# The second layer's routing, moved out of its own stage into the attention

## The chip, the cores and the metric

The kernel runs on one core of a Trainium2 chip. The time is device time in microseconds (us) for one execution of the whole program; three executions of the kernel before gave 1161.24, 1163.33 and 1164.51 us. The core has five instruction queues that run side by side and wait for each other by semaphores: TensorE (PE; its weight loads are shown as PEld), VectorE (DVE), ScalarE (ACT), GpSimd (POOL) and SyncE (SP), which here only issues transfers.

## What is computed

The input x has 16 sequences of 256 tokens, 128 wide, all in fp32. Three layers follow each other, each on a layer norm of x, and each adds its result to x:

```python
x = x + 0.5 * ffn(layernorm(x), ...)     # mixture of 8 experts, top 2
x = x + attn(layernorm(x), ...)          # 16 heads of 64, causal
x = x + 0.5 * ffn(layernorm(x), ...)     # the same experts again
# in ffn: which experts a token goes to, and with what weights
x_hyper = project_to_ball(x @ Wp + bp)   # norm at most 0.95
arg  = 1 + 2 * |x_hyper - c|^2 / ((1 - |x_hyper|^2) * (1 - |c|^2) + eps)
dist = arccosh(arg)                      # c: one centroid for each expert
comb = softmax over the two nearest experts of -dist
out  = sum over these two of comb * (gelu(x @ W1 + b1) @ W2 + b2)
```

## The kernel before

The 4096 tokens are 32 tiles of 128 (a sequence is two tiles); x stays in SBUF as `x_tok`. Each engine's program is a list in a fixed order, written by hand; nothing is reordered. The stages are routing(0), moe(0), attention, routing(1), moe(1).

**Routing** goes over 4 groups of 8 tiles. For a group DVE takes the moments (`group_moments`) and 1/sqrt by shifts and Newton steps (`inverse_root`, L905); ACT normalizes into `rec` (L729), a record for each token; PE turns the tiles (L493); ACT copies them (`xT_r`, L738); PE multiplies them by the router's weights (L506, L507); ACT sums squares (L748); DVE then does `group_experts` (L956): distances, the two nearest experts, counts, which PE adds up over the partitions (L516 to L518), and from them the place of each (token, expert) pair in a list that is sorted by expert, in blocks of 512 pairs. `pos_i` (L1053) is the finished list of places. POOL writes the records to these places in DRAM, one indirect transfer for each tile and choice, 16 for a group (`scatter`, L423). A group's places depend on the counts of the groups before it, so the groups are in sequence. At the end DVE works out which expert owns each block (`owners`, L1067), and SP then loads the weights of the first 4 blocks (L327, 1 MB each), waits until all records are written (L344), and loads the first blocks of records (L335).

**moe** takes 23 blocks, each 4 chunks of hidden units, with the products in three passes. POOL scatters the outputs of a block to `pair_out` (L431); SP fetches them back in 4 groups of 8 tiles, as soon as enough blocks are stored (`fetch`, L312); DVE adds them to x (`add_back`, L1219 and L1221); SP stores the result.

**Attention** is a pipeline of 16 x 8 = 128 units (a sequence and a pair of heads). In slot i each engine works on units of different ages: PE does the scores of unit i+2 (L632), the values of unit i (L647), the output projection of unit i-1 (L658), queries and keys of unit i+4 (L568 to L570), and turns the probabilities of unit i+1 (L681). DVE does row maxima (L1278), the context's copy (L1286), the reciprocal of the row sums (L1295, which waits for ACT's exponentials, L855), and a copy of the turned probabilities (L1305). POOL multiplies by the reciprocals (L457). At a few slots of each sequence PE also does work of the next one (`turn_tokens`, `latents`, `values`, after L681). After the last pair of heads of a sequence DVE adds the attention's output to x (L1310), in the next slot; from then on the sequence's x is final for the second layer's router. In slots 1 to 4 DVE also does a part of the first layer's `add_back` (L1289), between the context's copy and the reciprocal.

Only after the last slot do all engines enter routing(1): PE by the lines

```python
            pe.wait_ge(pt_done[1], UNITS)
            routing(1)
```

and POOL issues the 64 scatters of routing(1) after its 128 units.

## Time and profile before

| what | value |
|---|---|
| median of 3 runs | 1163.33 us (1161.24 to 1164.51) |
| profiled execution, device time | 1163.07 us |
| its span (first to last instruction) | 1161.3 us |
| PE busy | 906.1 us, 78% |
| DVE busy | 816.6 us, 70% |
| ACT busy | 680.2 us, 59% |
| POOL busy | 537.6 us, 46% |
| HBM read and written | 77.67 MB and 43.63 MB |

The engines' busy times overlap, and each is an average over stages that differ. The page's row of PE in 40 slices is `3340099999799999999999999999953302999991`: slices are 29 us, so PE is at 9 tenths in moe(0), in the whole attention and in moe(1), and falls to 5, 3, 3, 0, 2 in the slices from about 840 to 980 us, which is routing(1). In the same slices the granted clock of PE falls from 9 tenths to 7, 6, 6, 5, 5 or so.

### The profile page before, as it was taken

Reading aid. Unit: us, or ns where it says so; the run is one execution under the profiler, and the core shown is the slowest. Engines: PE = TensorE matmul, PEld = TensorE weight load, DVE = VectorE, ACT = ScalarE, POOL = GpSimd, SP = SyncE. Lnnn points to the kernel's source line nnn. Section 1 sums busy time; section 2 is a strip of 40 time slices with the busy share of each in tenths; the row PEclk is TensorE's granted clock in tenths of the full one; section 3 lists DMA queues with packets and bytes.
Section 4 is the critical chain, followed back from the end, with each engine's and each line's share of the span. In section 5 each row is a group of like instructions: output and inputs, shape, how many; then the busy total and the mean of one; then the engine's idle time right before and its main releaser. Section 6 shows DMA issues by size and latency. Waiting matters only on the chain.

```text
span 1161.3 us, 21164 instructions
## 1 busy us (share of the span) xinstructions
PE 906.1 (78%) x6217; PEld 735.9 (63%) x6217; DVE 816.6 (70%) x3204; ACT 680.2 (59%) x1928; POOL 537.6 (46%) x606
## 2 busy tenths in 40 slices
PE   3340099999799999999999999999953302999991
PEld 3340077777678878887888788888743201777771
DVE  6888468888576666666666666666558881788883
ACT  6220077777567677776776777777742201777771
POOL 1366626655644444434444444344404564466554
PEclk9665589999999999999999999999976655999996
DMA  9816547787270000000000000000000116577774
GB/s 329 315 45 214 206 145 230 245 274 236 80 252 1 2 1 2 1 1 2 2 1 2 2 2 1 2 1 3 1 1 31 45 42 224 174 241 247 258 228 137
DMA packets 58545, 122.67 MB, mean 106 GB/s; under 512 B 8248, under 2 KB 33216, under 8 KB 51520
## 3 DMA queue, kind: packets, MB, share of 16 engines
q1 hardware_dynamic: 47712, 100.38, 25.8%
q0 software_dynamic: 9984, 20.73, 5.2%
q8 instruction: 51, 0.84, 0.3%
q14 instruction: 62, 0.51, 0.1%
q10 hardware_dynamic: 736, 0.22, 0.1%
HBM read 77.67 MB, written 43.63 MB: 104 GB/s over the span
## 4 chain that ended last, share of the span: by engine, by line
PE 67%; DVE 18%; issue 6%; POOL 3%; ACT 2%; DMA 2%; SPq 0%; POOLq 0%; DVEq 0%; ACTq 0%
PE pair L632 9%; PE pair L647 9%; PE pair L681 7%; PE pair L658 7%; PE pair L568 4%; PE pair L570 4%; PE pair L569 4%; PE pair L537 3%; PE pair L539 3%; PE pair L538 3%; PE pair L548 3%; PE pair L549 3%; PE pair L556 3%; PE pair L564 2%; PE pair L525 2%
## 5 line engine op out<-in xcount | busy, mean ns | idle before, releaser
L457 POOL TENSOR_TENSOR big<-big,row_rec 128x256 f32<-128x256 f32 (+1 forms) x256 | 206.1, 826 | 305.5 <-DVE row_rec L1295 305.5
L855 ACT ACTIVATE big<-xg_mem,neg_max 128x128 f32<-128x128 f32 (+1 forms) x512 | 226.8, 444 | 147.2 <-DVE neg_max L1278 147.2
L431 POOL DMA_INDIRECT pair_out<-yout_mem,row_i x184 | 188.2, 1023 | 159.5 <-DVE yout_mem L1180 116.5
L423 POOL DMA_INDIRECT lists<-rec,pos_i x128 | 127.8, 998 | 141.2 <-DVE pos_i L1053 104.6
L792 ACT ACTIVATE big<-pair,bias_at 128x512 f32<-128x512 f32 x184 | 126.7, 689 | 74.3 <-PE pair L539 70.3
L1161 DVE TENSOR_TENSOR ring_lo<-big,ring_hi 128x512 fp32r<-128x512 f32 x184 | 127.4, 693 | 54.6 <-ACT ring_hi L797 44.8
L1278 DVE CUSTOM_DVE_ANT_0 xg_mem<-pair,later 128x128 f32<-128x128 f32 (+1 forms) x512 | 151.8, 352 | 15.3 <-PE pair L632 15.1
L632 PE MATMUL pair<-xg_mem 64*128 64x256 f32 (+1 forms) x1024 | 118.8, 351 | 0.5 <-DVE neg_max L1278 0.5
L1295 DVE RECIPROCAL row_rec<-row_sum 128x4 f32<-128x4 f32 x128 | 22.7, 177 | 137.1 <-ACT big L855 137.1
L632 PEld LDWEIGHTS pair<-xg_mem 64*128 64x128 f32 x1024 | 88.5, 186 | 39.4 <-issue 31.4
L681 PE MATMUL pair<-ident,big 128*128 128x128 f32 x768 | 104.6, 272 | 2.4 <-POOL big L457 2.4
L855 ACT ACTIVATION_READ_ACCUMULATOR big<-xg_mem,neg_max 128x1 f32 x512 | 95.7, 187 | 0.0
L658 PE MATMUL pair<-w_out_sb,big 128*128 128x128 f32 x512 | 91.0, 301 | 0.0
L681 PEld LDWEIGHTS pair<-ident,big 128*128 128x128 f32 x768 | 86.9, 140 | 2.6 <-POOL big L457 2.6
L568 PE MATMUL pair<-seq_hl,att_w 128*128 128x256 f32 x256 | 82.8, 324 | 1.9 <-ACT xg_mem L876 1.9
L525 PE MATMUL pair<-ident,xg_mem 128*128 128x128 f32 x184 | 29.5, 285 | 68.2 <-DMA xg_mem<-lists 68.2
L548 PE MATMUL pair<-ring_hi,wring_mem 128*128 128x512 f32 x184 | 79.9, 434 | 1.0 <-DVE ring_hi L1157 1.0
L658 PEld LDWEIGHTS pair<-w_out_sb,big 128*128 128x128 f32 x512 | 66.7, 190 | 21.8 <-issue 21.8
L493 PE MATMUL pair<-ident,rec 128*128 128x128 f32 x64 | 13.8, 388 | 84.7 <-ACT rec L729 76.1
L537 PE MATMUL pair<-xb,wring_mem 128*128 128x512 f32 x184 | 74.6, 405 | 4.2 <-DVE xb L1149 4.2
L876 ACT ACTIVATE xg_mem<-pair 128x512 f32<-128x512 f32 x128 | 74.2, 580 | 2.5 <-PE pair L570 2.5
L785 ACT ACTIVATE xb<-pair 128x512 fp32r<-128x512 f32 x46 | 27.2, 592 | 82.6 <-issue 53.8
(241 smaller groups left out, 2240.5 us busy)
## 6 DMA issues: line engine op xcount, KB each, us to landing
wring_mem<-wrec SPq DMA_DIRECT2D x46, 1024.0 KB, 6.4
lists<-empty SPq DMA_DIRECT2D x46, 264.0 KB, 4.9
xg_mem<-lists SPq DMA_DIRECT2D x46, 264.0 KB, 2.8
stage_mem<-pair_out SPq DMA_DIRECT2D x16, 512.0 KB, 6.8
wrec<-wring_mem SPq DMA_DIRECT2D x4, 1024.0 KB, 10.9
wrec<-att_w SPq DMA_DIRECT2D x4, 1024.0 KB, 12.2
pair_out<-yout_mem,row_i POOLq DMA_INDIRECT x184
x_tok<-in_x SPq DMA_DIRECT2D x4, 512.0 KB, 11.0
```

Source lines behind the costliest of these rows:

```text
L423: G.indirect_dma_start(lists[f][:, :], bass.IndirectOffsetOnAxis(ap=pos_i[n % 2][:, k, i:i + 1], axis=0), rec[:, g * WT + i, :], None).the ...
L431: G.indirect_dma_start(pair_out[:, :], to, yout[n % 2][:, q, :], None).then_inc(y_stored[n % 2], 16)
L457: last = G.tensor_tensor(p_sb[k][:, :, cols], p_sb[k][:, :, cols], r, ALU.mult)
L548: T.matmul(y_bank[n % 2], ws[:, at:at + P], h_hi[s % HR], start=c == 0, stop=False)
L568: T.matmul(dst, lhs_hl[0], rhs_hl[1], start=True, stop=False)
L632: last = T.matmul(s_bank[j][:, dst], m[:, q0:q0 + P], m[:, SEQ:SEQ + keys], start=True, stop=True)
L658: last = T.matmul(o_bank[:, t * P:(t + 1) * P], ctx_sb[k][:, t * P:(t + 1) * P], w_out_sb[:, h, :], start=h == 0 and t == 0, stop=h == PAI ...
L681: last = T.transpose(t_bank[j][:, t * P:(t + 1) * P], p_sb[k][:, j, t * P:(t + 1) * P], ident[:])
L792: A(h_f[s % HR], h_bank[s % 3], ACT.Gelu, bias=bias_at[:, n % BLOCKS, c:c + 1]).then_inc(gelu_done, 1)
L855: last = A(p_sb[k][:, j, cols], s_sb[k][:, j, cols], ACT.Exp, bias=neg_max[:, k, j, t:t + 1], scale=-1.0, accum_out=row_sum[:, k, j, t:t + 1])
L1161: V.tensor_tensor(h_lo[k], h_f[k], h_hi[k].bitcast(F32), ALU.subtract).then_inc(h_lo_done, 1)
L1278: last = V.tensor_tensor_reduce(s_sb[k][:, j, cols], s_bank[j][:, cols], later[:, cols], 1.0, 3e38, ALU.add, ALU.min, accum_out=neg_max[:, ...
```

## The change

For the second layer, routing is no longer a stage. Its steps are spread over the attention's slots. After a sequence's x is final (slot 8(b+1)), it goes, at the slots after that one: moments at the end of the same slot (`moments_two`), the power -1/2 on POOL (`root_moments`), normalization by ACT at slot +1, the turn of its two tiles on PE at slot +2 (`turn_two`), the router's product at slot +3 (`route_two`), squares by ACT and a copy of the products by DVE at slot +4. The rest of the routing is done for a group of tiles when all its sequences are there: 9 pieces on DVE, one a slot (`group_piece`), the count on PE in the 11th slot, and 4 more pieces on DVE (`place_piece`), which end with `pos_i`. POOL takes over the roots (its operation `pow` on 8 and 16 columns, or 4 and 8, in place of DVE's Newton steps) and scatters a tile (2 transfers) in every second slot. The groups of the second layer have 8, 8, 8, 4 and 4 tiles. The last group is done in one go at the last slot (132), since nothing is left to spread it over. The steps that prepare the next sequence are moved by one slot or two (`X_AT` and so on). Two tables that PE used for the router's bias row (`first_row`) give way to a product over one row; `cent` and `wp_t_sb` move into a shared buffer. The moe's fetch, add and store at the end go by the new groups, so that the last one has 4 tiles.

```diff
+    TOKEN_GROUPS = [[(g * WT, WT) for g in range(GROUPS)],
+                    [(0, WT), (WT, WT), (2 * WT, WT), (3 * WT, WT // 2), (3 * WT + WT // 2, WT // 2)]]
+    MOST = max(len(gs) for gs in TOKEN_GROUPS)
...
-        V1_AT, X_AT, LAT_AT, V0_AT = (0, 1), 2, 3, (5, 6)
-        SLOTS = range(-AHEAD, UNITS + 1)
+        X_AT, LAT_AT, V0_AT, V1_AT = 1, 2, (4, 5), (PAIRS - 1, PAIRS)
+        NORM2_AT, TURN2_AT, ROUTE2_AT, GROUP2_AT = 1, 2, 3, 4
+        PIECES, COUNT2_AT, PLACES = 9, 10, 4
+        SLOTS = range(-AHEAD, UNITS + GROUP2_AT + 1)
...
+        def routed(i, at):
+            b, r = divmod(i - at, PAIRS)
+            return b - 1 if r == 0 and 0 <= b - 1 < BATCH else None
...
+        def group_slot(g):
+            t0, m = TOKEN_GROUPS[1][g]
+            return (t0 + m) // QT * PAIRS + GROUP2_AT
...
+            def root_moments(b):
+                pool.wait_ge(mom_2, b + 1)
+                G.tensor_tensor(norm_2[:, 1, :], norm_2[:, 0, :], powers[:, 0:1].broadcast_to([P, QT]), ALU.pow) \
+                    .then_inc(root_2, 1)
+            def root_squares(g):
+                m = TOKEN_GROUPS[1][g][1]
+                pool.wait_ge(clip_2, g + 1)
+                G.tensor_tensor(root_on[:, 0:m], n2_clip[:, 0:m], powers[:, 0:1].broadcast_to([P, m]), ALU.pow).then_inc(rootn_2, 1)
+            def root_weights(g):
+                m = TOP * TOKEN_GROUPS[1][g][1]
+                pool.wait_ge(v_2, g + 1)
+                G.tensor_tensor(root_v[:, 0:m], pair_v(m), powers[:, 1:2].broadcast_to([P, m]), ALU.pow).then_inc(rootv_2, 1)
...
+                b = routed(i, 0)
+                if b is not None:
+                    root_moments(b)
+                g = group_step(i, 0)
+                if g is not None:
+                    root_squares(g)
+                g = group_step(i, PIECES - 1)
+                if g is not None:
+                    root_weights(g)
+                for g in range(LAST_GROUP - 1):
+                    t, r = divmod(i - group_slot(g) - COUNT2_AT - PLACES - 1, 2)
+                    if r == 0 and 0 <= t < TOKEN_GROUPS[1][g][1]:
+                        scatter(1, g, (t,))
+                if group_step(i, COUNT2_AT + PLACES + 1) == LAST_GROUP - 1:
+                    scatter(1, LAST_GROUP - 1)
+                if i == LAST_SLOT:
+                    root_squares(LAST_GROUP)
+                    root_weights(LAST_GROUP)
+                    scatter(1, LAST_GROUP)
...
             for i in SLOTS:
                 attention_slot(i)
-            for g in range(GROUPS):
-                scatter(1, g)
...
+            def turn_two(b):
+                pe.wait_ge(rec_2, b + 1)
+                pe.wait_ge(v_done[1], QT * min(b + 2, BATCH))
+                pe.wait_ge(x_lo_done, min(b + 3, BATCH))
+                for t in range(QT):
+                    last = T.transpose(tok_on[:, t * P:(t + 1) * P], rec[:, b * QT + t, 0:D], ident[:])
+                last.then_inc(rT_2, 1)
+            def route_two(b):
+                pe.wait_ge(rT_done_2, b + 1)
+                pe.wait_ge(lat_lo_done, min(b + 3, BATCH))
+                for t in range(QT):
+                    T.matmul(route_on[:, t, :], xT_on[:, t * P:(t + 1) * P], router_w[:], start=True, stop=False)
+                    last = T.matmul(route_on[:, t, :], ones[0:1, :], router_b[0:1, :], start=False, stop=True)
+                last.then_inc(route_2, 1)
+            def positions_two(g, i):
+                m = TOKEN_GROUPS[1][g][1]
+                pe.wait_ge(sel_2, g + 1)
+                pe.wait_ge(v_done[0], QT * min(i // PAIRS + 2, BATCH))
+                count(aux_bank[:, 0:E * m].rearrange("p (e t) -> p e t", t=m), aux_bank[:, P:P + E], m).then_inc(pos_2, 1)
...
-            pe.wait_ge(pt_done[1], UNITS)
-            routing(1)
...
+            def squares_two(b):
+                g, t0 = group_of(b)
+                act.wait_ge(route_2, b + 1)
+                for t in range(QT):
+                    r = route_on[:, t, 0:D]
+                    last = A(r, r, ACT.Square, accum_out=n2_on[:, t0 + t:t0 + t + 1])
+                last.then_inc(n2_2, 1)
...
-            routing(1)
...
+            def moments_two(b):
+                for t in range(QT):
+                    last = V.bn_stats(stats_2[:, t, :], x_tok[:, b * QT + t, :])
+                link(last)
+                if b > 0:
+                    dve.wait_ge(rec_2, b)
+                for t in range(QT):
+                    last = V.bn_aggr(mean_var_2[:, t, :], stats_2[:, t, :])
+                link(last)
+                V.tensor_scalar(norm_2[:, 0, :], mean_var_2[:, :, 1], LN_EPS, None, ALU.add).then_inc(mom_2, 1)
...
+            def group_piece(g, p):
+                t0, m = TOKEN_GROUPS[1][g]
+                n2 = n2_on[:, 0:m]
+                if p == 0:
+                    clip_squares(n2).then_inc(clip_2, 1)
+                if p == 1:
+                    dve.wait_ge(rootn_2, g + 1)
+                    ball_scale(root_on[:, 0:m], m)
+                    dve.wait_ge(dot_2, (t0 + m) // QT)
+                    link(V.tensor_tensor(at_m(0, m), dot_on[:, 0:m, :], per_token(scale[:, 0:m]), ALU.mult))
+                    projected_squares(n2)
+                if p == 2:
+                    distances_1(m)
+                if p == 3:
+                    distances_2(m)
+                if p == 4:
+                    nearest_1(at_m(1, m), 0, m)
+                    nearest_2(at_m(3, m), m)
+                if p == 5:
+                    without_first(t0, m)
+                    nearest_1(at_m(2, m), 1, m)
+                if p == 6:
+                    nearest_2(at_m(4, m), m)
+                if p == 7:
+                    counts(m).then_inc(sel_2, 1)
+                if p == 8:
+                    weight_squares(m).then_inc(v_2, 1)
+            def place_piece(g, p):
+                t0, m = TOKEN_GROUPS[1][g]
+                if p == 0:
+                    dve.wait_ge(pos_2, g + 1)
+                    V.tensor_copy(by_expert(10, m), aux_bank[:, 0:E * m].rearrange("p (e t) -> p e t", t=m))
+                    link(V.tensor_copy(tot_on[:], aux_bank[:, P:P + E]))
+                    V.tensor_copy(after_wait[:], tot_on[:, 0:1]).then_inc(taken_2, 1)
+                    new_blocks(g, tot_on[:])
+                if p == 1:
+                    addresses(g, m, by_expert(10, m))
+                if p == 2:
+                    dve.wait_ge(rootv_2, g + 1)
+                    weights(t0, m, root_v[:, 0:TOP * m])
+                if p == 3:
+                    pair_rows(GROUPS + g, m)
+                    carry(g)
...
+                b = routed(i, 0)
+                if b is not None:
+                    dve.wait_ge(o_mm, i)
+                    here = x_flat[:, b * SEQ:(b + 1) * SEQ]
+                    V.tensor_tensor(here, here, o_bank[:, 0:SEQ], ALU.add).then_inc(x_added, 1)
...
+                for p in range(PIECES):
+                    g = group_step(i, p)
+                    if g is not None:
+                        group_piece(g, p)
+                for p in range(PLACES):
+                    g = group_step(i, COUNT2_AT + 1 + p)
+                    if g is not None:
+                        place_piece(g, p)
...
-            routing(1)
+            for k in range(WR):
+                dve.wait_ge(w_loaded[k], 16 * len(range(k, BLOCKS, WR)))
+            dve.wait_ge(y_done, BLOCKS)
+            owners(1)
```

On PE, in the attention, before: the slots in which the next sequence's tokens are turned (L577) and its latents are made (L568 to L570 with `wd_hl`), from the turns of the probabilities (L681) on.

```order
L681 MATMUL pair<-ident,big 128x128 x6
L577 MATMUL pair<-ident,xT_r 128x128 x2
L632 MATMUL pair<-xg_mem 128x256 x2
...
L681 MATMUL pair<-ident,big 128x128 x6
L568 MATMUL pair<-seq_hl,wd_hl 128x256
L569 MATMUL pair<-seq_hl,wd_hl 128x256
L570 MATMUL pair<-seq_hl,wd_hl 128x256
L632 MATMUL pair<-xg_mem 128x256 x2
```

The same engine after, slots +2 and +3 of a sequence (L815 is the turn of the probabilities, L695 to L697 the latents, L766 the scores).

```order
L815 MATMUL pair<-ident,big 128x128 x6
L630 MATMUL pair<-ident,rec 128x128 x2
L695 MATMUL pair<-seq_hl,wd_hl 128x256
L696 MATMUL pair<-seq_hl,wd_hl 128x256
L697 MATMUL pair<-seq_hl,wd_hl 128x256
...
L815 MATMUL pair<-ident,big 128x128 x6
L637 MATMUL pair<-router_w,xT_r 128x136
L638 MATMUL pair<-router_b,ones 128x136
L637 MATMUL pair<-router_w,xT_r 128x136
L638 MATMUL pair<-router_b,ones 128x136
L766 MATMUL pair<-xg_mem 128x256 x2
```

Two turns and four products a sequence now stand in PE's queue between two slots; before, they stood behind the attention, in routing(1).

On DVE, before, the slot in which a sequence's x becomes final (L1310), from the context's copy on.

```order
L1286 COPY big<-pair 128x256
L1295 RECIPROCAL row_rec<-row_sum 128x4
L1305 COPY yout_mem<-pair 128x384
L1310 TENSOR_TENSOR x_tok<-x_tok,pair 128x256
L1227 BN_STATS stats<-x_tok 128x6 x2
L1230 BN_AGGR mean_var<-stats 128x2 x2
L1232 TENSOR_SCALAR var_eps<-mean_var 128x2
```

After, such a slot that also has a piece of a group of 8 tiles (the fifth, L1151 to L1158); L1585 is the addition to x, L1605 the reciprocal.

```order
L1579 COPY big<-pair 128x256
L1585 TENSOR_TENSOR x_tok<-x_tok,pair 128x256
L1151 TENSOR_REDUCE tok<-pair_f 128x8
L1152 TENSOR_TENSOR pair_f<-pair_f,tok 128x64
L1156 TENSOR_TENSOR pair_f<-pair_f,rank 128x64
L1157 TENSOR_REDUCE tok_s<-pair_f 128x8
L1158 TENSOR_TENSOR pair_f<-pair_f,tok_s 128x64
L1605 RECIPROCAL row_rec<-row_sum 128x4
L1615 COPY yout_mem<-pair 128x384
L1293 BN_STATS stats<-x_tok 128x6 x2
L1299 BN_AGGR mean_var<-stats 128x2 x2
L1301 TENSOR_SCALAR norm<-mean_var 128x2
```

The addition and the piece now stand ahead of the reciprocal and of the copy of the probabilities; all pieces stand at this place in their slots.

On POOL, before, from its last unit of the attention to the first output of moe(1) (L431), with what each waits for.

```order
L457 TENSOR_TENSOR big<-big,row_rec 128x2x128 [waits rec_done]
L457 TENSOR_TENSOR big<-big,row_rec 128x2x256
L423 DMA lists<-rec,pos_i 11776x132 [waits lists_empty,pos_done]
L423 DMA lists<-rec,pos_i 11776x132 x15
L423 DMA lists<-rec,pos_i 11776x132 [waits pos_done]
L423 DMA lists<-rec,pos_i 11776x132 x15
```

After, the same stretch: L520 is the power for the last sequence's moments, L526 and L531 those of the last group.

```order
L542 TENSOR_TENSOR big<-big,row_rec 128x2x256
L492 DMA lists<-rec,pos_i 11776x132 [waits pos_done]
L492 DMA lists<-rec,pos_i 11776x132
L492 DMA lists<-rec,pos_i 11776x132 [waits pos_done]
L492 DMA lists<-rec,pos_i 11776x132
L520 TENSOR_TENSOR norm<-norm,powers 128x2 [waits mom_2]
L492 DMA lists<-rec,pos_i 11776x132 [waits pos_done]
L492 DMA lists<-rec,pos_i 11776x132
L492 DMA lists<-rec,pos_i 11776x132 [waits pos_done]
L492 DMA lists<-rec,pos_i 11776x132 x7
L526 TENSOR_TENSOR root_on<-tok_s,powers 128x4 [waits clip_2]
L531 TENSOR_TENSOR root_v<-tok,powers 128x8 [waits v_2]
```

Of the 64 scatters, 44 now stand ahead of the attention's last unit on POOL. Behind it stand the last 4 of the third group, the 8 of the fourth and the 8 of the last, and the power on which the last group's pieces wait (L526) stands behind the fourth group's 8 scatters.

## Rows read from the trace of the kernel before

**Rows 1.** Busy by stretch: stretch, length, engines busy (count), clock, DMA share, GB/s

```profile
342.00:846.50 504.50, 497.01 (x4144) 403.84 (x4140) 331.79 (x1509) 355.11 (x1269) 206.15 (x258) 1.00 0.01 2
...
846.50:979.20 132.70, 32.39 (x184) 30.44 (x184) 91.84 (x494) 26.72 (x100) 62.49 (x64) 0.61 0.19 68
```

**Rows 2.** Timeline of PE around routing(1): start, length, line, tiles, [idle before <-releaser]

```profile
845.02 1.30 PE L658 MATMUL pair<-w_out_sb,big 128*128 128x128 f32 x8
...
979.25 1.11 PE L525 MATMUL pair<-ident,xg_mem 128*128 128x128 f32 x4 [33.47 <-DMA xg_mem<-lists]
```

**Rows 3.** Timeline of PE within routing(1)

```profile
864.28 1.04 PE L493 MATMUL pair<-ident,rec 128*128 128x128 f32 x8
...
868.28 0.47 PE L506 MATMUL pair<-router_w,xT_r 128*128 128x136 f32 x2 [2.96 <-DVE pair_f L966]
...
871.83 0.40 PE L507 MATMUL pair<-router_b,first_row 128*128 128x136 f32 x2
...
899.44 0.33 PE L516 MATMUL pair<-pair_f,ones 128*128 128x64 f32 x2
```

**Rows 4.** Timeline of DVE and PE in the attention: a usual slot; add_back's slot

```profile
610.26 0.18 DVE L1295 RECIPROCAL row_rec<-row_sum 128x4 f32<-128x4 f32 x1 [1.10 <-ACT big L855]
...
340.82 0.68 DVE L1219 TENSOR_TENSOR x_tok<-x_tok,stage_mem 128x512 f32<-128x512 f32 x1
...
342.14 0.17 DVE L1295 RECIPROCAL row_rec<-row_sum 128x4 f32<-128x4 f32 x1
...
342.86 0.87 PE L647 MATMUL pair<-yout_mem,work 128*64 128x256 f32 x8 [0.34 <-issue]
```

**Rows 5.** Timeline of DVE within routing(1), second group

```profile
890.35 0.17 DVE L963 TENSOR_SCALAR tok_s<-tok_s 128x8 f32<-128x8 f32 x1
...
897.43 0.22 DVE L993 TENSOR_TENSOR pair_f<-pair_f 128x64 f32<-128x64 f32 x1
...
900.74 0.17 DVE L1001 TENSOR_TENSOR tok<-tok 128x16 f32<-128x16 f32 x1
...
903.66 0.17 DVE L1033 SCALAR_TENSOR_TENSOR ex<-blk,cnt 128x8 f32<-128x8 f32 x1
...
905.99 0.27 DVE L1046 TENSOR_TENSOR pair_f<-pair_f 128x64 f32<-128x64 f32 x1
...
906.98 0.17 DVE L1053 CAST pos_i<-pos_f 128x16 int32<-128x16 f32 x1
```

**Rows 6.** Line L446 of POOL: ns min/median/max, first and last start, forms

```profile
L446 POOL TENSOR_TENSOR rstd<-var_eps,powers x16: 688/690/1122, 264.4 to 790.3; 128x2 f32<-128x2 f32 x16
```

**Rows 7.** Timeline of POOL and DVE: ln_apply beside POOL's product

```profile
594.67 1.61 POOL L457 TENSOR_TENSOR big<-big,row_rec 128x256 f32<-128x256 f32 x2 [2.07 <-DVE row_rec L1295]
...
594.97 1.40 DVE L1240 TENSOR_SCALAR xT_r<-x_tok,mean_var,rstd 128x128 f32<-128x128 f32 x2
```

**Rows 8.** Timeline of POOL and SP: last group's scatters, loads of moe(1)

```profile
953.94 0.96 POOL L423 DMA_INDIRECT lists<-rec,pos_i  x1 [0.90 <-DVE pos_i L1053]
...
974.00 0.96 POOL L423 DMA_INDIRECT lists<-rec,pos_i  x1 [0.31 <-issue]
...
960.91 3.65 SPq L327 DMA_DIRECT2D wring_mem<-wrec  x4
...
976.47 2.23 SPq L335 DMA_DIRECT2D xg_mem<-lists  x5
```

**Rows 9.** Busy time in one us, columns as in rows 1

```profile
975.00:976.00 1.00, 0.00 (x0) 0.00 (x0) 0.00 (x0) 0.00 (x0) 0.00 (x0) 0.50 0.24 80
```

**Rows 10.** DMA issues: out<-in, queue, count, size each, us from issue to landing

```profile
stage_mem<-pair_out SPq DMA_DIRECT2D x16, 512.0 KB, 6.8
...
xg_mem<-lists SPq DMA_DIRECT2D x46, 264.0 KB, 2.8
...
big<-in_wuv SPq DMA_DIRECT2D x1, 512.0 KB, 14.0
```

**Rows 11.** Timeline of DVE at the program's end

```profile
1154.95 0.69 DVE L1219 TENSOR_TENSOR x_tok<-x_tok,stage_mem 128x512 f32<-128x512 f32 x1 [12.56 <-DMA stage_mem<-pair_out]
```

661 lines of the change are left out of this document (392 added, 269 removed).

## The prediction

> **What bounds the kernel now.** I read the page's 40 slices first: PE is at 9 tenths everywhere except the first routing and a hole from about 840 to 980 us. The busy time by stretch puts numbers on both sides of that hole [rows 1]. In the attention PE is busy 497.0 of 504.5 us at the full clock (1.00 granted, 2.4 GHz); DVE is at 66%, ACT 70%, POOL 41%. So the attention is bound by PE, and each us of PE work that is put into it costs about a us. In the hole PE is busy 32 of 132.7 us at a mean clock of 0.61, while DVE works 91.8 us in a chain of short dependent instructions. PE's timeline gives its edges: the last attention product ends at 845.02 + 1.30 = 846.32, and the first of moe(1) starts at 979.25, behind the transfer of the first records [rows 2]. The hole is 132.9 us, and the change shortens this.
>
> The sum is made against the profiled execution, 1163.1 us (span 1161.3 and 1.8 around it), which is 0.3 us below the median of the three runs.
>
> **A. PE work put into the attention: +22.** For each sequence two turns and two router products. Eight turns take 1.04, so two take 0.26. Eight tiles of products take 871.83 + 0.40 - 868.28 = 3.95, so two take 0.99 [rows 3]. That is 1.25 a sequence, and 15 of the 16 lie inside the attention: 18.7. Four groups are counted there, three products each; the first of such three takes 0.33 [rows 3], so a count is at most 1.0, and I take 0.75: 3. The new form of the bias product has the same number of columns; I leave its time. These rows are at the full clock, as the attention is.
>
> **B. Stalls in the attention: +14, between 0 and 35.** The pieces stand on DVE ahead of the reciprocal. Behind it are queued the copy of the turned probabilities, which PE's next values wait for, and POOL's product, which PE's next turn waits for. The reciprocal waits 1.10 for ACT in a usual slot [rows 4]; this is the cover. The trace has one thing that stands at this very place, add_back's two additions, from 340.82 to 342.14: the reciprocal then comes without a wait, and PE idles 0.34 before its values [rows 4]. So a piece up to 1.1 is free, and beyond it nearly every tenth is a tenth of PE. By the second group of routing(1) [rows 5] the addresses take 905.99 - 903.66 = 2.3; pair rows 1.0 and, with carry's seven short instructions, some 2.0; the weights (from 900.74, nine instructions) 1.65; the first nine pieces together 7.1 (890.35 to 897.43), so about 0.9 each. The count's reading with the new blocks I put at 1.8. Over the cover that is 1.2 + 0.9 + 0.6 + 0.7, and about 1 for the fifth piece, which shares its slot with the addition to x: 4 to 5 for each group. The instructions cost about 0.17 whether they have 8 or 64 columns, so the group of 4 is no cheaper. Four groups make 17. PE's own extra work in the slots of values takes some of this, and the copy of the router's products (DVE waits for ACT's squares) adds some. I take 14. The lower end, 0, is that PE's added work hides it all; the upper, 35, that each overshoot costs twice, once by the values and once by the turn.
>
> POOL's power is seen with 2 columns only: 0.69 [rows 6]. It now runs with 8 and 16. If all of the 0.69 is fixed, nothing is lost; if it grows with the columns, it is 2.8 and 5.5, and the second piece waits for it. I take 1.0, nearest to the row; the other end is rival 3. POOL's other additions (two scatters in every second slot, 2 x 1.34 by [rows 8]) follow its product of 1.61 in a slot of some 4.2 and fit.
>
> **C. The hole: 132.9 becomes 57, -76.** From the attention's last PE instruction (0), the last sequence and the last group in order:
> 1. DVE adds to x (+0.5), and then must first do the fourth group's addresses (2.2), then the moments: +3.7. POOL's power 0.7, DVE's scale: +4.8.
> 2. ACT normalizes two tiles, PE turns them, ACT copies, PE multiplies at the half clock (2 tiles, 2.0), ACT squares: +10. DVE clips: +10.5.
> 3. Now DVE needs POOL's power. But POOL has before it, since the fourth group's places are ready at about +7.4, the 8 scatters of that group. Sixteen take 974.00 - 953.94 = 20.1 from first to last, 1.34 each; most are 1.26, so 8 take 10.1 [rows 8]: POOL is free at +17.6, the power is done at +18.5. This wait is 7 to 8 us long and is new.
> 4. Pieces 2 to 8: 7.1 [rows 5], to +25.6. The powers of the weights and the count at the half clock run beside each other, to +27. Then reading and new blocks 1.8, addresses 2.2, weights 1.65, pair rows 1.2: the last places are ready at +34.
> 5. From the last places the end is as before, with 8 scatters for 16. Before, the loads of the weights were issued 7.0 after the first scatter (960.91 against 953.94) and the records' loads 2.5 after the last scatter's start (976.47 against 974.00) [rows 8]. The 4 MB of weights kept the transfer engines busy until 975.3: in the us from 975 on their share is 0.24 [rows 9], 14.4 after the issue. So before, weights had landed when the records were asked for. Now the weights are issued at +41.5 (five groups make `owners` 0.4 longer) and landed at +56, while the records are asked for at +46. Both go through SP's queue, so I put the records at +56.5 and PE at +57. A 512 KB load issued behind others took 14.0 [rows 10], against 6.8 for the median of those behind little.
> What is late next, after the routing itself is gone, is thus the load of the weights.
>
> **D. The end: -4.** The last group has 4 tiles. Two of four additions go, 1.4 [rows 11]. The fetch and the store move half as much: 6.8 for 512 KB, 2.8 for 264 KB [rows 10]; these medians give up to 4 each, but the last fetch landed 5.6 after its issue and part of that is fixed; I take 1.5 and 0.8.
>
> The normalizations, copies and squares on ACT (2.1 a sequence against 30% idle) and the first routing's edits I put at 0: PE waits there for others. The steps moved by a slot keep their distance to each other.
>
> Sum: 1163.1 + 22 + 14 - 76 - 4 = 1119.
>
> **A rule that speaks against the change.** The first of the two normalizations at 594.97 ends only when POOL's product from 594.67 does; the pair takes 1.40 [rows 7], though it handles half as many columns as one addition of add_back does in 0.68 [rows 4]. The Trainium skill ("SBUF — State Buffer", Who interferes with whom) says that DVE in a two-port mode and GpSimd hold a shared port exclusively, for a whole instruction; by that rule, the trace agrees. The change puts scatters and more such DVE instructions into the same slots. By the rows, pieces start after the context's copy, when POOL's product is over, and meet scatters in few slots; I leave the sum as it is. By the rule at its worst it is the mechanism of rival 4.
>
> **Rivals.**
> 1. *The records do not wait for the weights.* They land 2.8 after their issue [rows 10], at +49: 8 less, 1111. For: the first weights alone suffice for PE. Against: one queue, and the transfer engines' share of 1.0. The Trainium skill ("DMA: Bandwidth & Descriptors", Queues, rings and completion order) has each engine consume one ring's descriptors in order; by it this rival falls. 17%.
> 2. *The stalls are hidden.* B is 0 to 4, as PE is longer in the slots where the long pieces fall: 1107. 13%.
> 3. *DVE and POOL are heavier than that.* Powers of 2.8 and 5.5 stall PE some 3 a group and lengthen the hole by 3, and pieces cost twice: 1119 + 10 + 3 + 7 = 1139. For: only two columns are seen. Against: DVE has 34% idle in the attention, and the pieces and steps add 46 + 20 = 66 us of 530. 17%.
> 4. *Slower.* PE becomes bound by DVE in every sequence through the shared port. The price is 1.40 - 0.68 = 0.72 a collision [rows 4, 7]. The gain outside the attention is 80, less 22 of PE work 58, or 3.6 a sequence; it decides from 5 collisions in each sequence. At 6, 4.3 a sequence or 69: 1163.1 - 80 + 22 + 69 = 1174. Against: in rows 7 a sequence of 33 has one. 3%.
> 5. *The groups do not get off the tail,* since a wait (empty lists, a bank of PSUM) holds a group's scatters to the end: each of the 8-tile groups left there costs 20 of scatters; three make 1119 + 60 = 1179, one 1139. Against: SP has nothing queued but the empty lists in the attention. 2%.
>
> **The numbers.** My forecast has 48%, with 1112 to 1127 as its own range. The range that should hold 8 in 10 reaches over rival 1, most of 2 and up to 3: 1102 to 1139. A difference of 0.3% (3.5 us) is what a measurement here can tell from none. Faster by more than this: 0.95; within it 0.01; slower 0.04 (rival 4 and half of 5).
>
> **What would show it.** The additions to x (L1585) come every 33.1 us before; every 35 to 36 after, about 34.4 if B is 0, over 37 if rival 3 or 4 holds. In the hole, POOL's power at L526 starts right behind 8 scatters while DVE idles 7 to 8 before it; if not, C's third step is wrong. The first records' turn (L525's successor) starts 57 after the last attention product, and the transfer share is 1.0 until then; if it starts at 49, rival 1. L526 and L531 give the power's price. Wrong altogether if PE's busy time in the attention is far from 519, or if the stretch behind the first turn of moe(1) (182 us) changes by more than the 4.

## The result: 1.3% faster, a third of the gain forecast

| | before | after |
|---|---|---|
| device time, median | 1162.44 us (1161.24 to 1164.51, 4 runs) | 1147.26 us (1146.57 to 1147.99, 4 runs) |
| ratio, 95% interval | | 0.9868 (0.985 to 0.9885) |
| span of the profiled execution | 1161.3 us | 1144.8 us |

The forecast was 1119, its range 1102 to 1139. The time lies above the range. The span is cut below at three events that both traces have: the first addition of an attention's output to x, the last one, and the first turn of moe(1). Before, the turn is at 979.25 [rows 2] and after at 963.69; the additions, before and then after (line, count, ns min/median/max, first and last start, shapes):

```profile
L1310 DVE TENSOR_TENSOR x_tok<-x_tok,pair x16: 408/410/420, 358.6 to 846.4; 128x256 f32<-128x256 f32 x16
```

```profile
L1585 DVE TENSOR_TENSOR x_tok<-x_tok,pair x16: 402/404/421, 374.5 to 908.7; 128x256 f32<-128x256 f32 x16
```

| stretch | before | after | difference | forecast |
|---|---|---|---|---|
| start to first addition | 358.6 | 374.5 | +15.9 | 0 |
| first to last addition, 15 sequences | 487.7 | 534.2 | +46.5 | +36 (A, B) |
| last addition to first turn of moe(1) | 132.9 | 55.0 | -77.9 | -76 (C) |
| first turn to the end | 182.1 | 181.1 | -1.0 | -4 (D) |

So the hole closed as worked out. The first two rows hold the miss: 26 of the 28 us. The additions are usually 35.3 to 35.7 apart, against 33.1 before, which is what the forecast gave as its sign (35 to 36), though, as shown below, not for its reasons.

Busy by stretch, the attention and the hole of after, in the columns of [rows 1], and for comparison before between its two additions:

```profile
374.50:908.70 534.20, 510.81 (x4192) 416.25 (x4191) 377.73 (x1810) 370.55 (x1339) 271.41 (x318) 1.00 0.02 7
907.86:963.69 55.83, 5.21 (x16) 3.64 (x17) 24.70 (x126) 1.91 (x7) 23.22 (x22) 0.54 0.32 117
```

```profile
358.63:846.36 487.73, 480.72 (x4008) 390.72 (x4007) 320.66 (x1461) 343.46 (x1228) 199.32 (x250) 1.00 0.01 2
```

PE is busy 510.8 against 480.7 us, +30.1, and idle 23.4 against 7.0, +16.4. The forecast had 22 and 14. The edges of the hole, from PE's timeline of after, answer to [rows 2]:

```profile
906.56 1.30 PE L792 MATMUL pair<-w_out_sb,big 128*128 128x128 f32 x8
...
963.69 0.69 PE L652 MATMUL pair<-ident,xg_mem 128*128 128x128 f32 x2 [29.13 <-DMA xg_mem<-lists]
```

907.86 to 963.69 is 55.8 us, for the 57 forecast.

**Where the first 15.9 us are.** PE's matmuls in the first routing, first of before, then of after (start, length, line, tiles, rows x columns):

```profile
19.90 0.66 PE L507 MATMUL pair<-router_b,first_row 128*128 128x136 f32 x2
20.35 0.66 PE L506 MATMUL pair<-router_w,xT_r 128*128 128x136 f32 x2
...
23.71 0.40 PE L506 MATMUL pair<-router_w,xT_r 128*128 128x136 f32 x2
23.94 0.40 PE L507 MATMUL pair<-router_b,first_row 128*128 128x136 f32 x2
...
25.10 1.04 PE L493 MATMUL pair<-ident,rec 128*128 128x128 f32 x8
```

```profile
19.32 0.79 PE L607 MATMUL pair<-router_w,xT_r 128*128 128x136 f32 x2 [1.33 <-DVE router_b L1398]
20.05 0.82 PE L608 MATMUL pair<-router_b,ones 1*128 1x136 f32 x2
20.80 0.82 PE L607 MATMUL pair<-router_w,xT_r 128*128 128x136 f32 x2
...
31.30 1.97 PE L595 MATMUL pair<-ident,rec 128*128 128x128 f32 x8
```

The bias half of each product is now `1*128 1x136`: one row of weights instead of 128. Before, a product follows every 0.45 us, and from 23.48 every 0.23, as the clock goes from the half level (1.2 GHz) to the full one (2.4); after, every 0.75 throughout, and the group of eight tiles ends at 31.3 instead of 25.1. The weight loads on PEld, of before and of after, show why:

```profile
19.68 0.56 PEld L507 LDWEIGHTS pair<-router_b,first_row 128*128 128x128 f32 x2
20.13 0.56 PEld L506 LDWEIGHTS pair<-router_w,xT_r 128*128 128x128 f32 x2
```

```profile
20.05 0.50 PEld L608 LDWEIGHTS pair<-router_b,ones 1*128 1x128 f32 x2 [0.25 <-issue]
20.79 0.50 PEld L607 LDWEIGHTS pair<-router_w,xT_r 128*128 128x128 f32 x2 [0.25 <-issue]
```

Before, the load at 20.13 is that of the product at 20.35: it starts 0.22 ahead, under the product of 19.90. After, the load at 20.79 starts with its own product at 20.80, and PEld has been idle 0.25 ahead of it, each time. No load lies under a product of the other number of rows. At the full clock, in the attention, the same four products of a sequence are 0.43 apart, against 0.23 in the second routing of before (3.95 for eight tiles in [rows 3], with 0.40 for a pair):

```profile
893.76 0.40 PE L637 MATMUL pair<-router_w,xT_r 128*128 128x136 f32 x2
894.09 0.49 PE L638 MATMUL pair<-router_b,ones 1*128 1x136 f32 x2
...
895.37 0.81 PE L766 MATMUL pair<-xg_mem 64*128 64x256 f32 x6
```

1.61 us from the first product to what follows, where the forecast had 0.99.

**A clock that the row does not show.** The eight turns at 31.30 take 1.97, and the same eight at 864.28 take 1.04 [rows 3]: after's first routing is at the half level. Yet its granted clock reads 1.00 there. First after, then k128_all, the experiment below whose first routing is that of before:

```profile
30.00:60.00 30.00, 16.68 (x50) 11.70 (x50) 22.12 (x129) 7.14 (x29) 6.36 (x7) 1.00 0.71 280
```

```profile
30.00:60.00 30.00, 10.85 (x67) 10.19 (x68) 26.09 (x144) 7.63 (x31) 11.98 (x13) 0.66 0.75 293
```

So the length of an instruction known from elsewhere tells the level, and a granted clock of 1.00 that stands unchanged from a trace's start doesn't.

### The profile page after: what moved, and what is told of

It reads as the page before. It is cut to its first block, busy times and chain, and to the rows that moved or that the text cites. A ratio compares the mean times of both kernels' runs of the same rounds, so it can differ in the third digit from the quotient of the medians.

```text
span 1144.8 us, 21284 instructions
## 1 busy us (share of the span) xinstructions
PE 934.9 (82%) x6223; PEld 744.8 (65%) x6223; DVE 805.6 (70%) x3185; ACT 681.6 (60%) x1940; POOL 571.3 (50%) x633
## 4 chain that ended last, share of the span: by engine, by line
PE 60%; DVE 17%; issue 9%; ACT 8%; POOL 4%; DMA 1%; DVEq 0%; POOLq 0%; ACTq 0%; SPq 0%
PE pair L781 6%; PE pair L766 6%; PE pair L815 5%; PE pair L792 5%; ACT big L1020 4%; PE pair L664 3%; PE pair L666 3%; PE pair L665 3%; PE pair L675 3%; PE pair L676 3%; PE pair L683 3%; PE pair L695 3%; PE pair L697 3%; PE pair L696 3%; PE pair L607 2%
## 5 line engine op out<-in xcount | busy, mean ns | idle before, releaser
L492 POOL DMA_INDIRECT lists<-rec,pos_i x128 | 130.1, 1016 | 111.3 <-DVE pos_i L1241 77.4
L766 PE MATMUL pair<-xg_mem 64*128 64x256 f32 (+1 forms) x1024 | 118.2, 349 | 0.6 <-DVE neg_max L1571 0.6
L766 PEld LDWEIGHTS pair<-xg_mem 64*128 64x128 f32 x1024 | 88.2, 186 | 38.4 <-issue 28.6
L815 PE MATMUL pair<-ident,big 128*128 128x128 f32 x768 | 104.6, 272 | 2.3 <-POOL big L542 2.3
L1605 DVE RECIPROCAL row_rec<-row_sum 128x4 f32<-128x4 f32 x128 | 22.8, 178 | 96.7 <-ACT big L1020 96.1
L815 PEld LDWEIGHTS pair<-ident,big 128*128 128x128 f32 x768 | 86.9, 140 | 2.5 <-POOL big L542 2.5
L695 PE MATMUL pair<-seq_hl,att_w 128*128 128x256 f32 x256 | 82.6, 323 | 1.9 <-ACT xg_mem L1041 1.9
L664 PE MATMUL pair<-xb,wring_mem 128*128 128x512 f32 x184 | 74.7, 406 | 4.2 <-DVE xb L1435 4.2
L666 PE MATMUL pair<-xb,wring_mem 128*128 128x512 f32 x184 | 73.2, 398 | 0.0
L665 PE MATMUL pair<-xb,wring_mem 128*128 128x512 f32 x184 | 72.8, 396 | 0.0
```

The costliest lines, as they stand in the source:

```text
L492: G.indirect_dma_start(lists[f][:, :], bass.IndirectOffsetOnAxis(ap=pos_i[n % 2][:, k, i:i + 1], axis=0), rec[:, t0 + i, :], None).then_in ...
L695: T.matmul(dst, lhs_hl[0], rhs_hl[1], start=True, stop=False)
L766: last = T.matmul(s_bank[j][:, dst], m[:, q0:q0 + P], m[:, SEQ:SEQ + keys], start=True, stop=True)
L815: last = T.transpose(t_bank[j][:, t * P:(t + 1) * P], p_sb[k][:, j, t * P:(t + 1) * P], ident[:])
```

## The experiments

Times are medians; each ratio is to the kernel before, run beside it in the same job (1163.99, 1163.84, 1162.77 and 1162.88 in the four). Differences between kernels are differences of these ratios times 1163; the intervals make such a difference good to some 2 to 2.5 us. The edits are shown shortened: tests of the form `if b is not None` are left out, and two statements may share a line.

### The bias product: four kernels

**k128_all.** The changed kernel has no room for `first_row`'s tile any more, so `router_b` keeps its first row and `ones` stands in:

```
-    T.matmul(to, ones[0:1, :], router_b[0:1, :], start=False, stop=True)
+    T.matmul(to, ones[:], router_b[:], start=False, stop=True)          # and the same in route_two
-    V.tensor_copy(router_b[:], bank[4][:, 2 * P:2 * P + R_COLS])
+    V.tensor_scalar(router_b[:], bank[4][:, 2 * P:2 * P + R_COLS], ident[:, 0:1], None, ALU.mult)
```

> The changed kernel with the router's bias product over 128 rows again, in both layers: the weights are the full tile of ones and router_b keeps only its first row (multiplied by the first column of the identity), so that the sum is the same and no tile is added. Start from the changed kernel's 1147.3. Theory (a product of 1 row between products of 128 rows lets no weights be loaded under the product ahead, and costs the first layer's routing its rise of the clock): the first routing gives back the 17.7 us (x's first addition goes from 374.5 back to about 357), each of the 16 sequences' products of the second layer give back about 0.6 us (4 products at 0.43 us apart, against 0.23 in the kernel before), 10 together: about 1120, 1116 to 1124. Rival 1 (the 17.7 us come from the other edits of the first routing: the views of pair_f, the split of the record's columns): 1137 (the second layer's part alone). Rival 2 (the products over 1 row are not on the path in the attention): 1129.5.

Measured: **1121.9**, ratio 0.9641 (0.9625 to 0.9657), 26.4 less than the changed kernel. The two traces differ by as much (1118.1 for 1144.8).

**k128_first** has this in the first layer alone.

```
-    last = T.matmul(to, ones[0:1, :], router_b[0:1, :], start=False, stop=True)      # in route alone
+    last = T.matmul(to, ones[:], router_b[:], start=False, stop=True)
```

> As the run before, but over 128 rows in the first layer's routing alone; the products inside the attention keep 1 row. Theory: 1147.3 - 17.7 = 1129.6, and slower than the run with both by 10 (0.6 a sequence). Rival 2 (no part of it on the attention's path): equal to the run with both. Rival 1: no change, 1147.

Measured: 1130.0, ratio 0.9709 (0.9693 to 0.9725): 18.5 less than the changed kernel, 7.9 more than k128_all. The first addition is at 358.1 for 374.5, and the attention takes 534.5, as in the changed kernel.

**before_k1**, the kernel before with `ones[0:1, :], router_b[0:1, :]` for `first_row[:], router_b[:]`.

```
-    last = T.matmul(to, first_row[:], router_b[:], start=False, stop=True)
+    last = T.matmul(to, ones[0:1, :], router_b[0:1, :], start=False, stop=True)
```

> The kernel before with this one part of the change: the bias product over 1 row, in both layers' routings. Theory: both routings lose alike. The first loses 17.7; the second, whose products run at full clock in part (0.23 apart, 32 in 7.4 us at rows of half clock too), loses 10 to 18: 1162.4 + 28 to 36 = 1190 to 1198. Rival 1: 1162 (no loss from this part).

Measured: 1200.8, ratio 1.0316 (1.0299 to 1.0333): 36.8 lost by this one line. The first weights' load of moe(0) comes at 144.1 instead of 126.4, so 17.7 of it are in the first routing and 19 in the second.

**grouped_k1** is the changed kernel with two loops in the first routing: 8 products over 128 rows, then the 8 over one row. Three tiles' sums in a bank are opened before any is closed, and the values that come out are not the same, so this is a kernel for timing alone; the instructions, their shapes and their number are the same.

```
-    for i in range(WT): matmul(xT_r ... router_w); matmul(ones[0:1] ... router_b[0:1])
+    for i in range(WT): matmul(xT_r ... router_w)
+    for i in range(WT): matmul(ones[0:1] ... router_b[0:1])
```

> The changed kernel with the first routing's products in another order: in each group first the 8 products over 128 rows, then the 8 bias products over 1 row, so that the number of rows changes twice a group rather than 16 times. The work is the same. Theory A (what costs is the change of the number of rows between two products): nearly all of the 17.7 comes back, some 15: 1132, and the products of a group follow at 0.45 us or less, in both halves. Theory B (a product over 1 row itself takes longer, or does not keep the clock up, whatever stands beside it): only the products over 128 rows quicken, so at most half comes back: 1138 or more, and the spacing in the second half stays 0.75. Rival 1: 1147.

Measured: 1132.1, ratio 0.9725 (0.9709 to 0.9741), 16.6 less than the changed kernel; the first addition is at 359.5, 15.0 earlier. PE's matmuls of grouped_k1, one line of the first group and then the third:

```profile
23.29 2.22 PE L610 MATMUL pair<-router_b,ones 1*128 1x136 f32 x16
...
52.92 1.97 PE L595 MATMUL pair<-ident,rec 128*128 128x128 f32 x8 [15.03 <-ACT rec L872]
56.00 3.99 PE L607 MATMUL pair<-router_w,xT_r 128*128 128x136 f32 x16 [1.11 <-ACT xT_r L880]
59.93 3.99 PE L610 MATMUL pair<-router_b,ones 1*128 1x136 f32 x16
```

In the third group the clock is at the half level in both kernels (eight turns take 1.97). There eight products over one row take 3.99, exactly as eight over 128 rows do: a product over one row is no dearer by itself. The cost is the change of the number of rows from one product to the next: 0.75 - 0.45 = 0.30 at the half clock, 0.43 - 0.23 = 0.20 at the full one. The third group agrees with the first of these: its products take 7.85 (56.00 to 63.85) for 12.0 in the changed kernel, with 2 changes for 16, and 4.15 / 14 is 0.30. In the first two groups the clock rises as well (the eight one-row products take 2.22 and 2.12 for 3.99), which gives back some 1.8 more in each. So the changes are most of the 15.0, and up to some 4 of it may be the clock's; these runs do not part the two further.

The Trainium skill ("TensorEngine Tiling (Array Packing)", Key Properties) says that a change of the tiling mode, as opposed to the tile, drains the engine; the traces fit this if a product over one row counts as another mode, which they do not show. The Trainium skill ("TensorE: Matmul & The Clock Gate", The mechanism) also says that a weight load overlaps a running product only where the row group differs; here it is measured otherwise: loads for products of equal rows overlap (0.45 apart with loads of 0.56 for two), and loads for the other number of rows don't.

With 128 rows the kernel does what the forecast's sum says:

```profile
357.20:883.40 526.20, 503.59 (x4193) 414.76 (x4191) 376.05 (x1811) 369.80 (x1339) 271.45 (x318) 1.00 0.02 7
```

The first addition is at 357.2 (-1.4), the attention is 526.2 (+38.5 for 36): PE busy 503.6, +22.9 for the 22 of step A, idle 22.6, +15.6 for the 14 of step B. The last addition to the first turn is 54.2, and the whole 1121.9 for 1119.

### What PE's new idle time is made of: five kernels on top of k128_all

**pieces_late** moves the groups' pieces from ahead of the reciprocal to the end of the slot.

```
     V.tensor_copy(pt_sb[k][:, 1, :], t_bank[1][:, 0:PC]).then_inc(pt_done[1], 1)
+    for p in range(PIECES): ... group_piece(g, p)        # and place_piece; both gone
+    for p in range(PLACES): ... place_piece(g, p)        # from ahead of V.reciprocal(row_rec...)
```

`scale_two` stays ahead of the reciprocal, other than the expectation has it.

> k128_all (1121.9) with the pieces of the groups' routing, scale_two and the places at the end of VectorE's slot, behind the reciprocal of the row sums and the copy of the turned probabilities, no longer ahead of them. The work is the same. Theory (what the prediction charged as stalls: the pieces hold up the reciprocal, for which POOL and by it PE wait): 4 to 10 us less, 1112 to 1118. Rival (they then hold up the next slot's maxima by the same amount): within 3 us of 1121.9, or more than it.

Measured: 1166.9, ratio 1.003 (1.0018 to 1.0041): 45 slower. What VectorE waits for between 340 and 880, in all, how often and at most, in k128_all and then in pieces_late:

```profile
DVE row_rec L1605 <- ACT big L1020: 92.3, 100, 1.4
```

```profile
DVE row_rec L1609 <- ACT big L1020: 117.9, 112, 1.4
```

In the kernel before, this wait is 132.2 in 120 slots (340 to 840). In k128_all it is 92.3 in a stretch of about as many slots: the pieces stand in it and are in part paid by it. Behind the reciprocal they stand ahead of the next slot's maxima instead, and PE pays: it idles 54.6 in the attention for 22.6. So the place was well chosen, and step B's cover is real. What the pieces still cost where they are is read off below, by sequence.

**dots_late** puts `dots_two` behind the maxima and the context's copy.

```
-    b = routed(i - 1, ROUTE2_AT); dots_two(b)            # ahead of the slot's maxima
+    b = routed(i - 1, ROUTE2_AT); dots_two(b)            # behind scale_two
```

> k128_all (1121.9) with VectorE's copy of a sequence's expert columns (dots_two) behind the slot's maxima and the copy of the context, no longer ahead of them. In k128_all VectorE waits there for ScalarE's squares 15 times, 12.8 us in all, and the maxima, on which ScalarE's exponentials and so PE wait, stand behind it. Theory (these waits are part of the 15 us of PE's new idle time in the attention): 8 to 12 us less, 1110 to 1114. Rival (the slot has slack there, or the values' products on PE, which wait for this copy, come late instead): within 3 us of 1121.9.

Measured: 1120.9, ratio 0.9638 (0.9624 to 0.9651): no change. A wait of 12.8 us on VectorE was no wait of the kernel.

**norm_late.** PE, ScalarE and VectorE of k128_all in slots 1 and 2 of a sequence:

```profile
610.05 0.87 PE L781 MATMUL pair<-y_mem,work 128*64 128x256 f32 x8 [0.54 <-ACT y_mem L1032]
...
614.91 0.87 PE L781 MATMUL pair<-yout_mem,work 128*64 128x256 f32 x8 [0.55 <-ACT yout_mem L1032]
...
610.04 0.87 ACT L977 ACTIVATE rec<-x_tok,norm 128x128 f32<-128x128 f32 x2
610.81 0.37 ACT L961 ACTIVATE seq_hl<-pair 128x256 fp32r<-128x256 f32 x1
...
611.21 0.42 DVE L1535 TENSOR_TENSOR seq_hl<-pair,seq_hl 128x256 fp32r<-128x256 f32 x1 [1.25 <-ACT seq_hl L961]
```

ScalarE normalizes the routed sequence (L977) ahead of x_hi (L961); VectorE waits 1.25 for that with its maxima behind it, and PE idles 0.55 at 614.91. The edit lets `normalize_two` follow `x_hi` in the next slot.

```
                     x_hi(b) ... lat_hi(b)
+    b = routed(i - 1, NORM2_AT); normalize_two(b)        # in the next slot
...
-    b = routed(i, NORM2_AT); normalize_two(b)            # at the slot's end
```

> k128_all (1121.9) with ScalarE's normalization of a routed sequence's tokens (0.87 us, 2 instructions) behind its x_hi of the next slot, no longer ahead of it. In k128_all PE idles 0.55 us in the same two slots of each sequence, both times for ScalarE's copy of the turned probabilities; the pieces of the groups' routing leave no idle time behind. Theory A (PE's new idle time comes from two steps of the sequence, one of them this one: ScalarE's normalization ahead of x_hi, for which VectorE's x_lo and so the maxima wait): 0.5 a sequence, 6 to 8 us less: 1114 to 1116. Theory B (the prediction's: the pieces ahead of the reciprocal make it): no change, 1122.

Measured: **1111.7**, ratio 0.9561 (0.9548 to 0.9574): 9.3 less. The attention is 516.5 for 526.2; PE idles 15.2 there for 22.6.

**The rest of the idle time is the pieces'.** Number the 15 stretches between the additions to x. By the slots of `group_piece` and `place_piece`, the 5th to the 9th piece of a group and its places fall into stretches 5 and 6, 9 and 10, 13 and 14; the first four pieces fall into 4, 8 and 12. Stretches 3 and 10 of norm_late, in the columns of [rows 1]:

```profile
426.18:460.26 34.08, 33.88 (x285) 27.83 (x285) 22.86 (x108) 25.16 (x92) 14.29 (x18) 1.00 0.01 2
669.22:705.92 36.70, 33.56 (x281) 27.55 (x280) 28.00 (x140) 25.18 (x92) 18.59 (x22) 1.00 0.03 9
```

PE idles 0.20 in the one and 3.14 in the other; before, it idles 0.3 to 0.5 in each of the first 14. In norm_late it idles 0.2 in stretches 1 to 4 and 0.5 in 7, 8, 11 and 12, together what it did before. In the six with pieces it idles 0.80, 1.18, 0.80, 3.14, 0.80 and 2.92, in all 9.6 for 2.0. So nearly all of the 8 us that are left (15.2 - 7.0) stand in those six; in k128_all too they hold 12.5 of the 22.6, the rest of their excess being the normalization's. No run takes the pieces out, so this goes by their place and not by an experiment.

**moments_mid** moves the routed sequence's moments behind slot 1's maxima.

```
-    b = routed(i, 0); dve.wait_ge(x_added, b + 1); moments_two(b)       # at slot 0's end
+    b = routed(i, NORM2_AT); dve.wait_ge(x_added, b + 1); moments_two(b)
                     # where scale_two stood; scale_two to slot 1's end, root_moments ahead of
                     # POOL's multiplication in slot 1
```

> k128_all (1121.9) with VectorE's moments of a routed sequence (5 instructions, 1.6 us with the wait for their writes) moved from the end of slot 0, ahead of the next slot's maxima, to behind slot 1's maxima and context copy, where VectorE waits for ScalarE anyway; their power and scale move with them. Theory A (the other of the two steps): 0.5 a sequence, 6 to 8 us less: 1114 to 1116. Theory B: no change or a loss, since VectorE does the same work.

Measured: 1127.7, ratio 0.9692 (0.9678 to 0.9705): 6 slower than k128_all. **moments_first**, on norm_late, puts them behind the addition to x.

```
     V.tensor_tensor(here, here, o_bank[:, 0:SEQ], ALU.add).then_inc(x_added, 1)
+    dve.wait_ge(x_added, b + 1)
+    moments_two(b)                                       # and gone from slot 0's end
```

> norm_late (1111.7) with VectorE's moments of a routed sequence in slot 0 right behind the addition to x, where VectorE waits 0.78 us for ScalarE's sums anyway, rather than at the end of the slot. There the moments' last addition (L1301) took 0.63 us against 0.17 where no multiplication of POOL runs beside it, and the next slot's maxima stood behind it. Theory A (that half of PE's new idle time comes from the moments ahead of the maxima; moments_mid lost because it only moved ln_apply into POOL's multiplication, 0.81 us each instead of 0.33): the addition takes 0.17, the maxima come about 0.5 earlier in each sequence: 4 to 8 us less, 1104 to 1108. Theory C (as soon as the moments go, ln_apply stands in POOL's multiplication in their place and ends when that ends): within 2 us of 1111.7.

Measured: 1112.0, ratio 0.9563 (0.955 to 0.9576): no change. VectorE and POOL of norm_late, then of moments_first, at the end of slot 0:

```profile
600.85 0.47 DVE L1293 BATCH_NORM_STATS2 stats<-x_tok 128x6 f32<-128x128 f32 x2
...
601.64 0.85 DVE L1301 TENSOR_SCALAR norm<-mean_var 128x2 f32<-128x2 f32 x1
602.40 0.59 DVE L1528 TENSOR_SCALAR xT_r<-x_tok,mean_var,rstd 128x128 f32<-128x128 f32 x2
602.92 0.28 DVE L1571 CUSTOM_DVE_ANT_0 xg_mem<-pair,later 128x128 f32<-128x128 f32 x1
...
600.86 1.60 POOL L542 TENSOR_TENSOR big<-big,row_rec 128x256 f32<-128x256 f32 x2
```

```profile
599.69 0.17 DVE L1301 TENSOR_SCALAR norm<-mean_var 128x2 f32<-128x2 f32 x1
...
600.34 1.80 DVE L1528 TENSOR_SCALAR xT_r<-x_tok,mean_var,rstd 128x128 f32<-128x128 f32 x2
602.06 0.28 DVE L1571 CUSTOM_DVE_ANT_0 xg_mem<-pair,later 128x128 f32<-128x128 f32 x1
...
600.19 1.60 POOL L542 TENSOR_TENSOR big<-big,row_rec 128x256 f32<-128x256 f32 x2
```

In norm_late the moments' last addition (L1301) takes 0.85 and ends with POOL's multiplication (600.86 + 1.60). In moments_first it takes 0.17, and ln_apply (L1528), now inside the multiplication, takes 1.80 for 0.59. Either way the maxima start right behind POOL's multiplication: 602.92 is 0.46 after its end, 602.06 is 0.27 after. This is the mechanism of rival 4, once a sequence, as [rows 7] had it; it is in the kernel before too. By the traces, moments_first is a little faster where no piece stands (stretches 1 to 3 take 33.8 for 34.1) and loses that in stretches 5, 9 and 13 (36.1 to 36.2 for 35.6), where a piece shares the slot with the addition and the moments.

### The stretch behind the attention, and the end: three kernels on top of k128_all

After's VectorE, POOL and SP there:

```profile
926.90 0.17 DVE L1119 TENSOR_SCALAR tok_s<-root_on 128x4 f32<-128x4 f32 x1 [7.45 <-POOL root_on L526]
...
925.82 1.05 POOL L526 TENSOR_TENSOR root_on<-tok_s,powers 128x4 f32<-128x4 f32 x1
941.28 1.04 POOL L492 DMA_INDIRECT lists<-rec,pos_i  x1 [6.22 <-DVE pos_i L1241]
...
948.62 3.64 SPq L395 DMA_DIRECT2D wring_mem<-wrec  x4
957.82 2.25 SPq L403 DMA_DIRECT2D xg_mem<-lists  x5
...
954.00:958.00 4.00, 0.00 (x0) 0.00 (x0) 0.00 (x0) 0.00 (x0) 0.00 (x0) 0.50 1.01 422
```

Step C in its order: the power (L526) right behind eight scatters at +18.0 with VectorE idle 7.45; the last places at +33.4 (forecast 34); weights issued at +40.8 (41.5), records at +50.0 (46). The last scatter starts at 951.63, and the records, which wait for it to land, are asked for 6.2 later, against 2.5 before [rows 8]: it lands late among the weights. Their turn on PE then comes 5.9 after the issue, where the forecast had 10.5 (+46 to +56.5) for the rest of the weights. The two differences nearly cancel in the sum. The transfer engines are full between.

**root_first** takes the fourth group's scatters behind the last group's first power.

```
-    if group_step(i, COUNT2_AT + PLACES + 1) == LAST_GROUP - 1:
-        scatter(1, LAST_GROUP - 1)
     if i == LAST_SLOT:
         root_squares(LAST_GROUP)
+        scatter(1, LAST_GROUP - 1)
```

> k128_all (1121.9) with POOL's first power of the last group ahead of the fourth group's 8 scatters instead of behind them. In the changed kernel VectorE waits 7.45 us there. Theory: the last group's places come 7 us earlier and with them its scatters and the records: 7 us less, 1115. Rival (the second power, now behind the scatters, takes the wait over): 3 us less or none.

Measured: 1114.6, ratio 0.9583 (0.957 to 0.9597): -6.7, for the 7 expected.

**records_first** issues one weight load ahead of the records for four.

```
-    for j in range(WR): load_weights(f, j)
+    for j in range(WR if f == 0 else 1): load_weights(f, j)
...
         load_input(f, j)
+        if j == 1: load_weights(f, 1), (f, 2), (f, 3)     # in the second layer
```

> k128_all (1121.9) with only the first of the four weight loads ahead of the second layer's records, and the other three behind the second block of records. In the changed kernel the DMA engines are busy at 1.0 with 4 MB of weights from 2 us after the first load until the records' block, the last scatter lands late in that, and the records land 6 us after their issue. Theory (the records wait behind the weights): the first turn comes 4 to 6 us earlier: 1116 to 1118. Rival (the scatters and records take as long anyway, or the weights of blocks 1 to 3 are then missing): within 2 us of 1121.9.

Measured: 1116.4, ratio 0.9593 (0.9579 to 0.9607): -5.6. The stretch from the last addition to the first turn is 49.9 for 54.2. Half of this is the scatters: the records are asked for 7.1 after the weights (930.41 and 923.30) for 9.4 in k128_all. The other half is the records themselves: their turn comes 2.9 after the issue for 4.9. So both wait among the weights, and rival 1 is out.

**stores_early.** The end of after, VectorE's last additions and SP (first issue, time to the last one):

```profile
1137.59 0.69 DVE L1507 TENSOR_TENSOR x_tok<-x_tok,stage_mem 128x512 f32<-128x512 f32 x1 [8.95 <-DMA stage_mem<-pair_out]
...
1134.88 6.03 SPq L447 DMA_DIRECT2D out<-x_tok  x5
...
1136.00:1138.00 2.00, 0.00 (x0) 0.00 (x0) 0.41 (x1) 0.00 (x0) 0.00 (x0) 0.50 1.08 326
```

The last group's additions start 17.4 earlier than in [rows 11] and are two for four, but the span ends only 16.5 earlier: from the end of the last addition to the end it is 5.8 (1139.01 to 1144.8), against 3.6 before. All five stores stand on SP behind the last fetch and leave together. The edit stores the first four groups ahead of that fetch.

```
     for g in range(2, len(TOKEN_GROUPS[f])):
+        if g == LAST_GROUP: the stores of groups 0 to 3, each behind its back_done
         fetch(f, g)
```

> k128_all (1121.9) with the outputs of the first four groups stored ahead of the fetch of the last group. In the changed kernel all five stores stand behind that fetch on SP, so that 2 MB leave at once at a DMA share of 1.1 from 1136 to 1142. Theory (the last group's smaller size is worth nothing because the stores of the other groups take its place): 2 to 4 us less, 1118 to 1120. Rival (the last store's own time sets the end): within 1 us of 1121.9.

Measured: 1118.4, ratio 0.9617 (0.9604 to 0.963): -2.8, little more than such a difference is good to. The trace shows both sides of it: from the last addition to the end it is now 2.7 for 5.4 in k128_all, but the last group's fetch lands 1.6 later behind the stores, so that the stretch from the first turn to the end is 179.4 for 180.5.

### Together

**combined** has all of root_first, records_first, stores_early, norm_late and moments_mid.

> k128_all with five edits at once: the power ahead of the scatters (alone -7.3), the records ahead of three weight loads (alone -5.5), and the three edits of this call (normalization, moments, early stores). The first two act one behind the other in the same chain, so both should count; the next two on different slots. Theory A: 1121.9 - 7.3 - 5.5 - 7 - 7 - 3 = 1092, 1089 to 1097. Theory B, where normalization and moments do nothing: 1106.

Measured: 1098.4, ratio 0.9446 (0.9433 to 0.9459). **combined_2** leaves moments_mid out.

> The combined kernel without its moved moments (which alone lost 5.4 us): the power ahead of the scatters, the records ahead of three weight loads, early stores, ScalarE's normalization behind x_hi. Sum of the parts from 1121.9: -7.3 - 5.5 - 2.8 - 9.3 = 1097; if the parts of the hole overlap, up to 1101.

Measured: **1096.6**, ratio 0.9434 (0.9421 to 0.9446), the fastest: 5.7% below the kernel before. The parts alone gave 6.7, 5.6, 2.8 and 9.3, in all 24.4; together they give 24.1. **combined_3** is combined_2 with moments_first.

> combined_2 with the moments behind the addition to x as in moments_first. Theory A: 1097 - 6 = 1091 (1088 to 1094). Theory C: the same as combined_2 within 2 us.

Measured: 1098.1, ratio 0.9438 (0.9425 to 0.945): theory C again.

## Why the prediction was wrong

- **Step A** counted the products' time from rows of 128-row weights and said of the bias product that "the new form" has "the same number of columns; I leave its time". This is the step that failed. Columns were the same, rows were not: 8 us of the attention (534.2 against 526.2). PE's added work was 30 for the 22; with the rows restored, 22.9.
- **The first routing's edits at 0**, since "PE waits there for others". The same line costs 18.5 there (k128_first). PE waits there between the groups, but everyone waits for its products within one: the chain of groups runs through them. A and this together are 26 of the 28 us.
- **Step B**: its size came out (15.6 for 14), its parts didn't, and that is luck. The pieces were put at 17; by the sequences in which they stand they cost some 8, the reciprocal's wait covering more of them than was thought. ScalarE's normalization ahead of x_hi, one of the steps of "2.1 a sequence against 30% idle" put at 0, makes 9 (7.4 of it as idle time of PE), by its place and not its amount. Two errors met in one number.
- **POOL's power** was taken as 1.0 for 8 and 16 columns. It takes 0.72 with 2, 1.05 with 4, 1.64 with 8 and 2.90 with 16. It cost nothing: in the attention VectorE waited for L526 under 1 us in all, and in the last group L531 ended 3 us before its reader.
- **Step C** held in its sum (-77.9 for -76, the stretch 55.8 for 57) and in its places but the last: the records were asked for 4 later and waited 4.6 less than worked out.
- **Step D** is mis-sized: -1.0 for -4. Additions and fetch are shorter (the last addition ends 3.1 earlier, counted from the first turn); the stores of 2 MB behind the last fetch took 2.2 of that back (5.8 for 3.6), and stores_early shows that they are the cause.
